# A mixture of experts on sorted rows: one set of tiles, or two sets, the second for the last group of tokens alone

### What does this kernel compute?

```python
xt = x.reshape(-1, dim)
scores = sigmoid((xt @ gate.T).astype(float32))
_, sel = top_k(scores + expert_bias[None, :], 2)
top_scores = take_along_axis(scores, sel, axis=1)
order = argsort(sel.reshape(-1), stable=True)      # sorted by expert
token_idx = order // 2
routed = xt[token_idx] * top_scores.reshape(-1)[order][:, None]
xb = routed.astype(bfloat16)
for e in range(8):
    h = silu(xb @ w1[e].T) * (xb @ w3[e].T)
    oe = h @ w2[e].T
    out_r = out_r + where((expert_ids == e)[:, None], oe, 0.0)
out = (silu(xt @ shared_w1.T) * (xt @ shared_w3.T)) @ shared_w2.T
out = out.at[token_idx].add(out_r)
```

### What was edited?

The sorted array gets two sets of regions: one for the rows of groups 0 to 2 (1536 + 128 rows for each expert), one for those of group 3 (512 + 128). Each set has its own table of tiles: 31 and 15 entries. The first table is made on VectorE after group 2's experts, the second where the only one was. The tiles of the first set are loaded without a wait for group 3's scatters. When eight tiles are still to be loaded, the results of groups 0 to 2 are loaded, once the results of the first 31 tiles have landed; those of group 3 are loaded after all tiles. The core of the diff:

```diff
-REGION = 2048 + P
-SORTED_ROWS = 8 * REGION + 8 * P
+REGION = (1536 + P, 512 + P)
+BLANK_AT = 8 * REGION[0]
+FROM = (0, BLANK_AT + 8 * P)
+SORTED_ROWS = FROM[1] + 8 * REGION[1]
...
-    TILES = (2 * GROUPS * TT * P - E) // P + E
+    SETS = ((2 * (GROUPS - 1) * TT * P - E) // P + E, (2 * TT * P - E) // P + E)
+    TILES = sum(SETS)
...
+        back_in = [k_in[0], k_in[1], first.group_in[0], first.group_in[1]]
+        back_from = [16 * 2 * GROUPS, 16 * 2 * GROUPS, 48, 96]
...
-            sp.wait_ge(s["ends_known"], 1)
-            for e in range(E):
-                end = sp.value_load(row_end[0:1, e:e + 1], min_val=0, max_val=E * REGION - P)
-                blank_rows(bass.ds(end, P), 1)
-            sp.wait_ge(T["blank_out"], 16 * (E + 1))
-            sp.wait_ge(s["scattered"], 16 * 2 * TT * GROUPS)
-            sp.wait_ge(s["table_done"], 1)
+            def blank_ends(k):
+
+                sp.wait_ge(s["ends_known"], k + 1)
+                for e in range(E):
+                    end = sp.value_load(row_end[0:1, k, e:e + 1], min_val=0, max_val=SORTED_ROWS - P)
+                    blank_rows(bass.ds(end, P), 1)
+
+            def rows_there(k):
+                sp.wait_ge(T["blank_out"], 16 * (E * (k + 1) + 1))
+                sp.wait_ge(s["scattered"], 16 * 2 * TT * (GROUPS - 1 + k))
+                sp.wait_ge(s["table_done"], k + 1)
+
+            def results_back(g, tiles):
+                for i in range(3):
+                    sp.wait_ge(y_out[i], 16 * len(range(i, tiles, 3)))
+                sp.dma_start(results[g], dram["results"].rearrange("(g t p k) d -> g p t k d", g=GROUPS, t=TT, k=2)[g]).then_inc(back_in[g], 16)
+
+            blank_ends(0)
+            rows_there(0)
             for j in range(TILES):
+                if j == 4:
+                    blank_ends(1)
+                if j == SETS[0]:
+                    rows_there(1)
+                if j == SETS[0] + 7:
+                    for g in range(GROUPS - 1):
+                        results_back(g, SETS[0])
                 if j >= 4:
                     sp.wait_ge(s["xt_copied"], j - 3)
                 tile = sp.value_load(of_tile[0:1, 1, j:j + 1], min_val=0, max_val=SORTED_ROWS // P - 1)
                 sp.dma_start(xr[j % 4], dram["sorted"][bass.ds(tile * P, P), :]).then_inc(row_in[j % 4], 16)
-            for i in range(3):
-                sp.wait_ge(y_out[i], 16 * len(range(i, TILES, 3)))
-            for g in range(GROUPS):
-                sp.dma_start(results[g], dram["results"].rearrange("(g t p k) d -> g p t k d", g=GROUPS, t=TT, k=2)[g]).then_inc(row_in[g], 16)
+            results_back(GROUPS - 1, TILES)
...
-                if g == GROUPS - 1:
-                    dve.tensor_copy(row_end[:, :], filled[0:1, :]).then_inc(s["ends_known"], 1)
+                if g >= GROUPS - 2:
+                    dve.tensor_copy(row_end[:, g - GROUPS + 2, :], filled[0:1, :]).then_inc(s["ends_known"], 1)
...
-                    tile_table()
+                    tile_table(1)
...
+                if g == GROUPS - 2:
+                    tile_table(0)
+                    c.link(dve.tensor_scalar(filled[:, :], iota[:, 0, :], float(REGION[1]), float(FROM[1]), ALU.mult, ALU.add))
...
                 for i in range(TILES + 3):
+                    if i == SETS[0]:
+                        pe.wait_ge(s["table_done"], 2)
...
                     if t == 0:
-                        pe.wait_ge(row_in[g], 16 * (len(range(g, TILES, 4)) + 1))
+                        pe.wait_ge(back_in[g], back_from[g] + 16)
```

More of the change, by code:

```diff
@@ L1128, in tokens_block @@
         table = sm[0][0:1, :, :].rearrange("p j k -> p (j k)")
-        table_mask = sm[1][0:1, :, :].rearrange("p j k -> p (j k)")[:, 0:TILES * E].rearrange("p (j e) -> p j e", e=E)
-        table_steps = sm[2][0:1, :, :].rearrange("p j k -> p (j k)")[:, 0:TILES * E].rearrange("p (j e) -> p j e", e=E)
+        table_mask = sm[1][0:1, :, :].rearrange("p j k -> p (j k)")[:, 0:SETS[0] * E].rearrange("p (j e) -> p j e", e=E)
+        table_steps = sm[2][0:1, :, :].rearrange("p j k -> p (j k)")[:, 0:SETS[0] * E].rearrange("p (j e) -> p j e", e=E)
         count = sb("tile_count", [1, P], F32)
-        row_end = sb("row_end", [1, E], I32)
+        row_end = sb("row_end", [1, 2, E], I32)
         xT_ps = [bank[i][:, :].bitcast(BF16)[:, 0:N].rearrange("p (k n) -> p k n", k=CT) for i in (0, 1)]
@@ L1185, in _ @@
             sp.wait_ge(s["const2"], 3)
-            blank_rows(slice(E * REGION, E * REGION + 8 * P), 8)
+            blank_rows(slice(BLANK_AT, BLANK_AT + 8 * P), 8)
             for g in range(GROUPS):
@@ L1460, in numbers @@
                 c.link(dve.tensor_copy(count[:, :], logit_ps[0:1, 0:P]))
-                c.link(dve.tensor_scalar(filled[:, :], iota[:, 0, :], float(REGION), None, ALU.mult))
+                c.link(dve.tensor_scalar(filled[:, :], iota[:, 0, :], float(REGION[0]), None, ALU.mult))
             def route(g):
@@ L1491, in places, with tile_table @@
                 c.link(dve.tensor_tensor(filled[:, :], filled[:, :], ranks[:, TT, :], ALU.add))
-                if g == GROUPS - 1:
-                    dve.tensor_copy(row_end[:, :], filled[0:1, :]).then_inc(s["ends_known"], 1)
-            def tile_table():
+                if g >= GROUPS - 2:
+                    dve.tensor_copy(row_end[:, g - GROUPS + 2, :], filled[0:1, :]).then_inc(s["ends_known"], 1)
+            def tile_table(k):
+                T_, at = SETS[k], sum(SETS[:k])
                 n, sums_ = table[:, 0:E], [table[:, 16 + 16 * i:16 + 16 * i + 12] for i in range(4)]
@@ L1500, in tile_table @@
                 over = table[:, 128:128 + E * 16].rearrange("p (e m) -> p e m", m=16)
-                first_, second = table[:, 256:256 + TILES], table[:, 320:320 + TILES]
+                first_, second = table[:, 256:256 + T_], table[:, 320:320 + T_]
+                mask, steps = table_mask[:, 0:T_, :], table_steps[:, 0:T_, :]
                 for i in range(4):
                     dve.memset(sums_[i][:, 0:4], 0.0)
-                c.link(dve.scalar_tensor_tensor(out=n, in0=iota[0:1, 0, :], scalar=-float(REGION), in1=filled[0:1, :], op0=ALU.mult, op1=ALU.add))
-                c.link(dve.tensor_scalar(n, n, 1.0 / P, None, ALU.mult))
+                c.link(dve.scalar_tensor_tensor(out=n, in0=iota[0:1, 0, :], scalar=-float(REGION[k]), in1=filled[0:1, :], op0=ALU.mult, op1=ALU.add))
+                c.link(dve.tensor_scalar(n, n, -float(FROM[k]), 1.0 / P, ALU.add, ALU.mult))
                 c.link(dve.tensor_tensor(over, n.unsqueeze(2).to_broadcast([1, E, 16]),
@@ L1510, in tile_table @@
                     c.link(dve.tensor_tensor(sums_[i + 1][:, 4:12], sums_[i][:, 4:12], sums_[i][:, 4 - (1 << i):12 - (1 << i)], ALU.add))
[L1511 to L1519, removed]
+                c.link(dve.tensor_scalar(less, sums_[0][:, 4:12], -1.0, float(REGION[k] // P), ALU.mult, ALU.add))
+                if k == 1:
+                    c.link(dve.tensor_scalar(less[:, E - 1:E], less[:, E - 1:E], float((BLANK_AT - SORTED_ROWS) // P), None, ALU.add))
+                wide = lambda ap: ap.unsqueeze(1).to_broadcast([1, T_, E])
+                c.link(dve.tensor_tensor(mask, count[:, 0:T_].unsqueeze(2).to_broadcast([1, T_, E]), wide(sums_[3][:, 4:4 + E]), ALU.is_ge))
+                c.link(dve.tensor_tensor(steps, mask, wide(less[:, 0:E]), ALU.mult))
+                c.link(dve.tensor_reduce(first_, mask[:, :, 0:E - 1], AX, ALU.add))
+                c.link(dve.tensor_reduce(second, steps, AX, ALU.add))
+                c.link(dve.tensor_scalar(of_tile[0:1, 0, at:at + T_], first_, float(EXPERT), None, ALU.mult))
+                dve.scalar_tensor_tensor(out=of_tile[0:1, 1, at:at + T_], in0=second, scalar=float(FROM[k] // P), in1=count[:, 0:T_],
+                                         op0=ALU.add, op1=ALU.add).then_inc(s["table_done"], 1)
             def experts(g):
```

### What does the profiler show before the change?

The page is one execution under the profiler, slowest core; times in us unless marked ns, Lnnn a source line. Parts: engine busy times, 40 slices in busy tenths (PEclk is TensorE's granted clock), DMA queues, the critical chain, the costliest instruction groups (busy, mean ns, idle before and its releaser), DMA issues. The chain is left out here.

```text
span 1131.6 us, 20569 instructions
## 1 busy us (share of the span) xinstructions
PE 982.1 (87%) x7310; PEld 445.2 (39%) x7340; DVE 818.9 (72%) x1262; ACT 692.6 (61%) x1517; POOL 457.0 (40%) x663
## 2 busy tenths in 40 slices
PE   6698969999998999987889998999889996797983
PEld 3244512232222222233344554455445454454541
DVE  8988879999998898964657736674867546644553
ACT  6699727889888788881226625662466357542440
POOL 4600524776666555014512233223546250142550
PEclk9899969999999899998999999999799997578996
DMA  5030142454446555307102013501079201023437
GB/s 191 10 103 1 29 148 83 132 167 136 131 155 170 143 190 149 106 32 163 54 22 48 11 38 102 114 10 39 24 115 144 54 34 61 1 75 98 130 108 297
DMA packets 91802, 108.04 MB, mean 95 GB/s; under 512 B 16675, under 2 KB 69046, under 8 KB 90678
## 3 DMA queue, kind: packets, MB, share of 16 engines
q1 hardware_dynamic: 72166, 74.70, 23.2%
q0 software_dynamic: 19536, 32.03, 10.9%
HBM read 75.57 MB, written 38.20 MB: 101 GB/s over the span
## 5 line engine op out<-in xcount | busy, mean ns | idle before, releaser
L754 DVE TENSOR_REDUCE maxima<-score_ps 128x2 f32<-128x1024 f32 x256 | 298.2, 1221 | 30.3 <-PE score_ps L792 29.8
L870 ACT ACTIVATE exp<-score_t_ps 128x512 f32<-128x512 f32 x512 | 278.5, 598 | 52.9 <-PE score_t_ps L810 42.9
L835 PE MATMUL mix_ps<-exp,weights_then_stacks 128*32 128x256 f32 x2048 | 173.5, 411 | 11.1 <-ACT mixed L884 11.1
L792 PE MATMUL score_ps<-weights_then_stacks 48*128 48x512 f16 x512 | 101.7, 393 | 11.3 <-DVE maxima L754 6.9
L810 PE MATMUL score_t_ps<-weights_then_stacks 49*128 49x512 f16 x512 | 101.7, 393 | 7.3 <-DMA weights_then_stacks<-maxima_rows 3.3
L1918 ACT ACTIVATE probs<-masked,max 128x128 f32<-128x128 f32 x256 | 98.9, 390 | 13.4 <-DVE max L1366 11.8
L835 PEld LDWEIGHTS mix_ps<-exp,weights_then_stacks 128*32 128x32 f32 x2048 | 56.8, 149 | 107.5 <-issue 51.1
L1904 ACT ACTIVATE silu<-bank 128x512 f32<-128x512 f32 x44 | 26.2, 596 | 94.3 <-PE bank L1640 94.3
L400 PE MATMUL nf_acc<-w_step,w_diag 128*128 128x512 bf16 (+1 forms) x264 | 60.3, 381 | 16.2 <-POOL w_diag L271 9.6
L1665 PE MATMUL bank<-w3T,tile_rows 128*128 128x512 bf16 x248 | 69.8, 379 | 0.9 <-issue 0.7
L810 PEld LDWEIGHTS score_t_ps<-weights_then_stacks 49*128 49x128 f16 x512 | 25.4, 93 | 110.1 <-ACT exp L870 79.4
(11 more groups left out here) (242 smaller groups left out, 2018.0 us busy)
## 6 DMA issues: line engine op xcount, KB each, us to landing
weights_then_stacks<-pieces_dram SPq DMA_DIRECT2D x128, 96.0 KB, 2.3
mix_dram<-mixed SPq DMA_DIRECT2D x32, 256.0 KB, 2.4
pieces_dram<-tile_rows POOLq DMA_DIRECT2D x28, 256.0 KB, 2.9
experts<-in_e_w POOLq DMA_DIRECT2D x24, 256.0 KB, 5.1
w1T<-sorted_dram SPq DMA_DIRECT2D x39, 129.0 KB, 2.2
weights_then_stacks<-in_ctx_v SPq DMA_DIRECT2D x16, 256.0 KB, 3.7
experts<-mix_dram SPq DMA_DIRECT2D x4, 1024.0 KB
experts<-inv_sums_dram SPq DMA_DIRECT2D x4, 1024.0 KB
```

The source lines that it names most:

```text
L754: dve.tensor_reduce(both, sps[s % 2][:, :, :], AX, ALU.max).then_inc(s_used, 1)
L792: ins = pe.matmul(sps[s % 2][:, a, :], qs[g % 4][rows, hh, t * P:(t + 1) * P], ks[g % 4][rows, hh, :], start=True, stop=True)
L835: ins = pe.matmul(mix_ps[32 * j:32 * j + 2 * R, cols], vt[b % 2][:, t, :, 4 * (g % 2) + j], ex[2 * t + j % 2][:, j // 2, cols], start=(r = ...
L870: act.activation(ex[s][:, a, :], stp[u % BANKS][:, :], ACT.Exp, scale=0.25).then_inc(st_used, 1)
```

### How long did it take before?

| | before |
|---|---|
| device time, median of 3 (lowest to highest) | 1128.43 us (1123.86 to 1130.87) |
| the profiled execution: its time, its span | 1133.36 us, 1131.6 us |
| busy PE / DVE / ACT / POOL, share of the span | 87% / 72% / 61% / 40% |
| mean granted TensorE clock, of full speed | 0.926 |
| last group's scatters into sorted rows (POOL), us from the start | 1006.87 to 1017.31 |
| the 39 tiles on PE | 1023.66 to 1103.56 |
| last output row issued from VectorE | 1125.67 |

### What did the forecast say?

TensorE was taken to set the pace of the tail's tiles, with a wait ahead of them and another behind. The terms -6.5 - 1.2 + 13.7 - 9.2 + 3.5 gave +0.3 us, no change: 1128 us, range 1122 to 1135.

### What happened to the run time?

Change in run time: +1.1%.

The changed kernel takes 1141.98 us (median of 4 runs, 1136.66 to 1146.59) beside 1129.08 us before (4 runs): a ratio of 1.0107, 95% interval 1.0072 to 1.0141, so about 12 us slower. Timed a second time on another occasion, it had the ratio 1.010 (1.0049 to 1.0151).

What follows compares the result with a forecast made beforehand.

Steps and rivals of the forecast that it cites:

- The start: Ahead of the first tile: three groups' tiles need only the last x_state addition, so the start moves 6.5 us forward.
- a TensorE that does not pause: First tile slots, which before ran partly at the lower clock: estimated to gain 1.2 us more.
- The first table in VectorE's idle time: Building it, about 4 us, falls into VectorE's 4.11 us of idle before 936.29 and costs nothing.
- Rounding up twice: Tiles of the tail: 31 + 15 for 39, seven more at a pace of 1.96 us, cost 13.7 us.
- The end: Behind the tiles: additions start about 8 us sooner and the stores gain a little more, 9.2 us in all.
- The collision of 3 MB of results with the tile loads on one queue: Among the tiles: the next tile load stands behind 7.9 us of results, some two slots ahead; stall of 3.5 us.
- A late wait for results: Late y_out wait and whole 3 MB hold tiles 8 us, stores catch up nothing: 1135 us, within 1% (band's chance 0.86).

### Why was the prediction wrong?

No change in time was forecast, 1128 us with 1122 to 1135 as its range; the measured time is 1142 us, 1.07% more. The forecast was a sum of five terms about the tail of the program. The cost of the extra tiles came as forecast, the gains were together 3.0 us smaller (16.9 us forecast, 13.9 measured), and one term was far off, by 7.3 us.

- The start. Tiles of the first three groups need not wait for the last group's scatters. The forecast took 6.5 us for it, and 1.2 us for a TensorE that does not pause. From VectorE's last addition to the first tile on TensorE the wait fell from 6.50 to 0.90 us, 5.6 us, as the first tile does not start at the very end of the addition. The first slots gained about 0.7 us: from the first tile to the last scatter of results the changed kernel takes 23.9 us more, which is 0.7 less than the 13.8 and 10.8 us below.
- The first table in VectorE's idle time was forecast to be free, and is: idle before the last group's first scores fell from 4.11 to 0.27 us.
- Rounding up twice, 46 tiles for 39, was put at 13.7 us. The kernel before with seven blank tiles added took 13.8 us more from first tile to last scatter, and 1.15% more time.
- The end. With three groups' results already back, 9.2 us were forecast, 7.6 us came. The last group's megabyte takes 6.08 us even alone, and TensorE stands 2.01 us for it.
- The collision of 3 MB of results with the tile loads on one queue. This is the step that failed: it was seen, and priced at 3.5 us where the traces show 10.8 us. A late wait for results was named as a way to the other side, with 8 us in all and 1135 us; that was too little too.

The main cause of the slower time: the change's gains (5.6 + 0.7 + 7.6 = 13.9 us) only pay for its seven extra tiles (13.8 us), and the loads of results in the middle of the tiles then cost 10.8 us with nothing against them. With those loads issued behind the last tile load, and nothing else altered, the kernel took 1.0014 times the time before (0.9986 to 1.0042). With all loads back at the end, both the pause and the end's gain were gone, and it took 1.0055.

The 10.8 us can be counted out in the changed kernel's trace. A tile load is normally issued about 5.7 us before TensorE turns the tile (issued at 1081.02 for the turn at 1086.75) and lands in 2.2, so it can lose 3.5 us unseen. The next load should have gone out one pace of the tiles, 1.96 us, after that one, at 1082.98, and went at 1086.74, since the sync engine first waited for results to land (until 1084.00) and then issued three loads: 3.8 us late. It landed 10.74 us after its issue, as it stood behind 3 MB: 8.5 us late. 3.8 + 8.5 - 3.5 = 8.8 us, and 10.78 us from turn to turn, less the pace of 1.96, is 8.8 too. Another 2.0 us went in the next three turns (3.17 + 2.53 + 2.22 - 3 x 1.96), at a granted clock of 0.68 after the pause, where 1.00 was granted before it. So the queue itself cost 5.0 us (8.5 - 3.5), where the forecast, with 7.9 us for the 3 MB and a lead of some two slots, had 3.5; the 3.8 us of late issue and the 2.0 us of the clock stood in its sum at nothing.

What makes the pause long is the order in the queue. With the three loads behind the last tile load, the last eight turns took 15.7 us, as undisturbed. With the three loads issued by ScalarE on its own queue, 3.8 us were lost among the tiles in place of 10.8, and 2.5 of these were ScalarE's own time for issuing, in which its work for the tiles stood still; TensorE waited 0.46 us for a tile load. The loads went out 2.65 us later relative to the tiles there, so the two costs differ by more than the order, but the landings show the order directly: a tile load issued behind the three megabytes landed after 10.74 us on the shared queue, and on a queue of its own after 6.23 us, while the other queue was still moving results. The Trainium skill (DMA: Bandwidth & Descriptors, section Queues, rings and completion order) says that descriptors of one ring are taken in ring order, and that a DMA engine takes turns between the queues it has work for, in packets. The traces agree with both, by these two landings: behind what was ahead of it on the shared queue, and slower than its usual 2.2 us but not last on its own.

The shared DMA engines are the second, smaller cause, and it does not go away with the order. Scatters of results, on GpSimd's queue in every kernel, took up to 7.3 us beside a load of results, where their median among undisturbed tiles is 2.4 us and the longest 4.3. With the loads behind the last tile load this cost 3.3 us, and with the loads three tiles apart it was part of the 4.8 us lost among the tiles; there TensorE also waited 2.18 us for a tile load that was issued 2.2 us late and stood behind one megabyte.

### What carries over to other kernels?

Before a large transfer is put among small ones that keep a pipeline fed, add up three numbers of the trace: how late its issue makes the next small load, how long its bytes take at the measured rate, less the lead of the small load beyond its landing time. Here that gives 3.8 + 7.9 - 3.5 = 8.2 us, and 8.8 were measured, with 2.0 more for the clock behind the pause. Put it behind the last small load of its queue if there is such a place; here that was worth 8 us in the pieces of the trace and 10 us in the timed ratios. A split of work into sets that are each rounded up to whole tiles costs the pace of a tile for every tile added, blank or not, so it has to save more than that at its two seams.

### What did the runs show of the hardware that was not expected?

- A load of 1 MB took 5.79 and 5.48 us to land as the first of four in its queue, and 6.08 us with no other load but beside the first stores of the output. So the three later ones did not visibly slow the first; no run had one with nothing beside it.
- A pause of 9 us cost 2.0 us more after its end: the granted clock was 0.68 over the next 7 us, and 1.00 before the pause and again from 1105.
- A scatter of 128 KB from another queue slowed from about 2.4 to 7.3 us while 1 MB loads ran; being on its own queue did not protect it.
- Issuing three loads of 1 MB in a row took ScalarE 0.38, 0.44 and 1.77 us: the third held it far longer than the others. Why is open.
